# Graph network kernel: gathered rows handed on by group of four slots, norms in two parts, setup compares in two parts

### Which function is being tuned?

```python
# layer 0: two rounds of normalized neighbour sums
deg  = segment_sum(1, row); w = rsqrt(deg)[row] * rsqrt(deg)[col]
y = x
for _ in range(2): y = segment_sum(w[:, None] * y[col], row)
x = layernorm(x + y)
# layer 1: a gated message for every edge
gate = silu(edge_attr @ W1.T + b1) @ W2.T + b2
gate = gate + sum(emb[z[src]] * (emb[z[dst]] @ adaptW.T))
cw   = where(d < 6, 0.5 * (cos(pi * d / 6) + 1), 0)
msg  = gate * h[dst] * (cw * mult[dst])[:, None]
agg  = segment_sum(msg, src) / clip(segment_sum(mult[dst], src), 1e-8)
x = layernorm(x + layernorm(h + agg) * gamma + beta)
```

### What was edited?

The gathered rows are signalled, copied and multiplied for each group of four slots in place of each octet. The three norms go through node blocks 0 to 14 and 15 to 24 as two parts, ScalarE squares and makes two of the bf16 casts, h + beta is made once by GpSimd, and the output is stored in two parts. Setup's compares are made for 80 of the 162 matmuls and then for the other 82; the cutoff's argument is made by GpSimd and ScalarE; the first ranking step and the first hidden-layer matmul stand before the wait for the counts. The value that decides on overflow is loaded once by each engine.

```diff
+        many_of = {}
         def overflowing(engine):
-            engine.wait_ge(S["many_made"], 2)
-            return engine.If(engine.value_load(many_i[0:1, 0:1], min_val=0, max_val=OVER) > 0)
+            if engine not in many_of:
+                engine.wait_ge(S["many_made"], 2)
+                many_of[engine] = engine.value_load(many_i[0:1, 0:1], min_val=0, max_val=OVER)
+            return engine.If(many_of[engine] > 0)
...
+        HALVES = ((0, 15), (15, 25))
...
-            sp.wait_ge(S["out_made"], 1)
-            sp.dma_start(out.rearrange("(b p) f -> p b f", p=L), t_a[:, :, :]).then_inc(S["out_stored"], 16)
-            sp.wait_ge(S["out_stored"], 16)
+            for i, (lo, hi) in enumerate(HALVES):
+                sp.wait_ge(S["out_made"], i + 1)
+                sp.dma_start(out.rearrange("(b p) f -> p b f", p=L)[:, lo:hi, :], t_a[:, lo:hi, :]).then_inc(S["out_stored"], 16)
+            sp.wait_ge(S["out_stored"], 32)
...
+            pool.wait_ge(S["rows_made"], 1)
+            pool.wait_ge(S["blocks_made"], 2)
+            pool.wait_ge(S["weight_in"], 16)
+            row_step(nc.gpsimd.tensor_scalar(cut_f[0], w_sb[:, :], 1.0 / 12.0, None, ALU.mult))
+            row_step(nc.gpsimd.tensor_scalar(cut_f[1], cut_f[0], MAGIC, MAGIC, ALU.add, ALU.subtract))
+            row_step(nc.gpsimd.tensor_tensor(cut_f[2], cut_f[0], cut_f[1], ALU.subtract))
+            nc.gpsimd.tensor_scalar(cut_f[3], cut_f[2], 0.5, -0.5, ALU.min, ALU.max).then_inc(S["cut_arg"], 1)
...
             def multiply(m):
-                u, of = m % 2, len(octet(m)) * GROUP
-                pool.wait_ge(S["got_copied"], m + 1)
+                u = m % 2
                 wait(pool, S["added"], m - 1)
-                nc.gpsimd.tensor_tensor(prod[:, u, 0:of, :], got[:, u, 0:of, 0:EMB], got[:, u, 0:of, EMB:2 * EMB], ALU.mult).then_inc(S["prod_made"], 1)
+                for i, n in enumerate(octet(m)):
+                    mine = slice(GROUP * i, GROUP * i + GROUP)
+                    pool.wait_ge(S["got_copied"], n + 1)
+                    nc.gpsimd.tensor_tensor(prod[:, u, mine, :], got[:, u, mine, 0:EMB], got[:, u, mine, EMB:2 * EMB], ALU.mult).then_inc(S["prod_made"], 1)
...
+            pool.wait_ge(S["parts_made"], 8)
+            pool.wait_ge(S["gemb_in"], 32)
+            nc.gpsimd.tensor_tensor(x_sb[:, :, :], h_sb[:, :, :], beta_sb[:, :].rearrange("p (a f) -> p a f", a=1).to_broadcast([L, NB, FEAT]), ALU.add).then_inc(S["hb_made"], 1)
...
-            nc.scalar.activation(edge_f[:, 1, :], edge_f[:, 0, :], ACT.Sin).then_inc(S["cut_done"], 1)
+            nc.scalar.activation(cut_f[2], cut_f[3], ACT.Abs).then_inc(S["cut_abs"], 1)
+            act.wait_ge(S["cut_abs"], 1)
+            nc.scalar.activation(cut_f[0], cut_f[2], ACT.Copy, scale=-2.0 * float(np.pi), bias=float(np.pi) / 2).then_inc(S["cut_abs"], 1)
+            act.wait_ge(S["cut_abs"], 2)
+            nc.scalar.activation(cut_f[1], cut_f[0], ACT.Sin).then_inc(S["cut_done"], 1)
...
+            def square_and_root(v, nth):
+                for i, (lo, hi) in enumerate(HALVES):
+                    act.wait_ge(S["centered"], 2 * nth + i + 1)
+                    nc.scalar.activation(t_b[:, 0:NB * FEAT].rearrange("p (b f) -> p b f", f=FEAT)[:, lo:hi, :], v[:, lo:hi, :], ACT.Square).then_inc(S["squared"], 1)
+                for lo, hi in HALVES:
+                    root(lo, hi)
...
-            root()
+            square_and_root(h_sb, 0)
+            hm, rest_h = [t[:, 0:NB * FEAT].rearrange("p (b f) -> p b f", f=FEAT) for t in (t_b, t_c)]
+            t3b = t3.rearrange("p j (b w) -> p j b w", w=TW)
+            for i, (lo, hi) in enumerate(HALVES):
+                act.wait_ge(S["hm_made"], i + 1)
+                nc.scalar.activation(t3b[:, 0, lo:hi, 0:FEAT], hm[:, lo:hi, :], ACT.Copy).then_inc(S["hi3_made"], 1)
+            for i, (lo, hi) in enumerate(HALVES):
+                act.wait_ge(S["rest3_made"], i + 1)
+                nc.scalar.activation(t3b[:, 1, lo:hi, 0:FEAT], rest_h[:, lo:hi, :], ACT.Copy).then_inc(S["mid3_made"], 1)
...
             def copy_got(m):
-                u, of = m % 2, len(octet(m)) * GROUP
-                act.wait_ge(S["got_done"], m + 1)
-                wait(act, S["prod_made"], m - 1)
-                nc.scalar.activation(by_group(got[:, u, 0:of, :]), got_ps(m)[:, :, :, AW:GW], ACT.Copy).then_inc(S["got_copied"], 1)
+                u = m % 2
+                wait(act, S["prod_made"], 2 * (m - 1))
+                for i, n in enumerate(octet(m)):
+                    act.wait_ge(S["got_done"], n + 1)
+                    nc.scalar.activation(got[:, u, GROUP * i:GROUP * i + GROUP, :], got_ps(m)[:, i, :, AW:GW], ACT.Copy).then_inc(S["got_copied"], 1)
...
-            root()
-            root()
+            square_and_root(t_a, 1)
+            square_and_root(t_a, 2)
...
-            pe.wait_ge(S["blocks_made"], 2)
+            pe.wait_ge(S["blocks_made"], 1)
             src_flat, dst_flat = [which.rearrange("p b t -> p (b t)") for which in (src_by, dst_by)]
             for g in range(STRIDE):
+                if g == FIRST_G:
+                    pe.wait_ge(S["blocks_made"], 2)
...
+            pe.wait_ge(batch_in[0], 64)
+            nc.tensor.matmul(hid_ps, w1t_sb[:, :], attr_r[:, 0, :], start=True, stop=True).then_inc(S["hid_done"], 1)
...
+                if m == HALVES[0][1] // 2:
+                    pe.wait_ge(S["parts_made"], 8)
...
-                last.then_inc(S["got_done"], 1)
+                    last.then_inc(S["got_done"], 1)
...
-            for a, which in enumerate((src_by, dst_by)):
-                for b in range(NB):
-                    last = V.tensor_scalar(which[:, b, :], blk16[:, a, 0:CHUNKS], float(b), None, ALU.is_equal)
+            for cut in (slice(0, FIRST_G), slice(FIRST_G, STRIDE)):
+                for a, which in enumerate((src_by, dst_by)):
+                    for b in range(NB):
+                        last = V.tensor_scalar(which[:, b, :].rearrange("p (t g) -> p t g", g=STRIDE)[:, :, cut],
+                                               blk16[:, a, 0:CHUNKS].rearrange("p (t g) -> p t g", g=STRIDE)[:, :, cut], float(b), None, ALU.is_equal)
...
-            link(V.tensor_scalar(f[0], w_sb[:, :], 1.0 / 12.0, None, ALU.mult))
-            link(V.tensor_scalar(f[1], f[0], MAGIC, MAGIC, ALU.add, ALU.subtract))
-            link(V.tensor_tensor(f[2], f[0], f[1], ALU.subtract))
-            link(V.tensor_scalar(f[3], f[2], -1.0, 0.5, ALU.mult, ALU.min))
-            link(V.scalar_tensor_tensor(f[1], f[2], 0.5, f[3], ALU.min, ALU.max))
-            V.tensor_scalar(f[0], f[1], -2.0 * float(np.pi), float(np.pi) / 2, ALU.mult, ALU.add).then_inc(S["cut_arg"], 1)
             dve.wait_ge(S["cut_done"], 1)
-            link(V.tensor_scalar(f[2], f[1], 0.5, 0.5, ALU.mult, ALU.add))
+            link(V.tensor_scalar(f[2], cut_f[1], 0.5, 0.5, ALU.mult, ALU.add))
...
+            dve.wait_ge(S["rows_stored"], 32)
+            sort_step(0, 0, 0, 0, back=False, seen=False)
...
-                sort_step(it, k, odd, times, back=not (isinstance(it, int) and it == k == 0))
+                begun = it * RING + k if isinstance(it, int) else 2
+                sort_step(it, k, odd, times, front=begun > 0, back=begun > 1)
+                if begun == 0:
+                    sort_step(0, 1, 0, 0, front=False)
...
+            def center(i, lo, hi, v):
+                link(V.tensor_reduce(n1[:, 2, lo:hi], v[:, lo:hi, :], AX.X, ALU.add))
+                link(V.tensor_scalar(n1[:, 3, lo:hi], n1[:, 2, lo:hi], 1.0 / FEAT, None, ALU.mult))
+                V.tensor_tensor(v[:, lo:hi, :], v[:, lo:hi, :], nb(n1[:, 3, :])[:, lo:hi, :], ALU.subtract).then_inc(S["centered"], 1)
+            def spread(i, lo, hi):
+                dve.wait_ge(S["squared"], norms[0] + i + 1)
+                link(V.tensor_reduce(n1[:, 2, lo:hi], tb3[:, lo:hi, :], AX.X, ALU.add))
+                V.tensor_scalar(n1[:, 0, lo:hi], n1[:, 2, lo:hi], 1.0 / FEAT, LN_EPS, ALU.mult, ALU.add).then_inc(S["root_arg"], 1)
+            def scaled(i, lo, hi, v):
                 roots[0] += 1
                 dve.wait_ge(S["root_done"], roots[0])
-                link(V.reciprocal(n1[:, 3, :], n1[:, 1, :]))
-                link(V.tensor_tensor(v3, v3, nb(n1[:, 3, :]), ALU.mult))
-
-            for i, (first, at, of) in enumerate(LAST_SUMS):
+                link(V.reciprocal(n1[:, 3, lo:hi], n1[:, 1, lo:hi]))
+                return V.tensor_tensor(v[:, lo:hi, :], v[:, lo:hi, :], nb(n1[:, 3, :])[:, lo:hi, :], ALU.mult)
...
+            def node_rows(i, lo, hi):
+                scaled(i, lo, hi, h_sb).then_inc(S["h_made"], 1)
+                dve.wait_ge(S["h_made"], i + 1)
+                V.tensor_tensor(tb3[:, lo:hi, :], h_sb[:, lo:hi, :], nb(mult_sb[:, :])[:, lo:hi, :], ALU.mult).then_inc(S["hm_made"], 1)
+            def first_rest(i, lo, hi):
+                dve.wait_ge(S["hi3_made"], i + 1)
```

(198 more changed lines are left out.)

### What does the profiler show before the change?

The page is one execution under the profiler, slowest core; times in us unless marked ns, Lnnn a source line. Parts: engine busy times, 40 slices in busy tenths (PEclk is TensorE's granted clock), DMA queues, the critical chain, the costliest instruction groups (busy, mean ns, idle before and its releaser), DMA issues. The chain is left out here.

```text
span 1762.2 us, 64042 instructions
## 1 busy us (share of the span) xinstructions
PE 1371.5 (78%) x21084; PEld 1149.0 (65%) x21084; DVE 1500.9 (85%) x6494; ACT 1130.0 (64%) x2289; POOL 1143.1 (65%) x1191
## 2 busy tenths in 40 slices
PE   4877777787877777787788787789948888888880
PEld 4654666666666656566666666688847878878770
DVE  9787999999999999999999999922268888888895
ACT  0232878878788778778887787774026666666660
POOL 7177777777777777777777777760016666666660
PEclk9999988888898898989888888899969999999995
DMA  6599556666566665555555555494748888888851
GB/s 249 176 319 302 156 172 188 178 199 196 175 186 189 195 187 184 171 171 175 163 170 162 176 170 158 158 363 182 263 142 242 245 242 244 243 244 241 245 165 14
DMA packets 277873, 352.55 MB, mean 200 GB/s; under 512 B 46280, under 2 KB 243034, under 8 KB 277716
## 3 DMA queue, kind: packets, MB, share of 16 engines
q1 hardware_dynamic: 243396, 294.40, 54.8%
q10 hardware_dynamic: 7200, 33.95, 5.2%
q0 software_dynamic: 27120, 22.03, 4.3%
HBM read 208.86 MB, written 141.34 MB: 199 GB/s over the span
## 5 line engine op out<-in xcount | busy, mean ns | idle before, releaser
L687 POOL DMA_INDIRECT records<-rec_r,pos_r x810 | 814.7, 1006 | 287.6 <-issue 230.5
L769 ACT ACTIVATE edges_or_nodes<-banks 128x1024 fp8e4<-128x1024 bf16 x325 | 315.1, 1023 | 13.6 <-PE banks L961 13.3
L1056 PE MATMUL banks<-edges_or_nodes,arena 125*128 125x81 bf16 x3900 | 261.3, 201 | 72.3 <-DVE banks L1527 46.1
L953 PE MATMUL banks<-keys_or_work 128*128 128x128 bf16 x1300 | 181.1, 297 | 163.4 <-DVE keys_or_work L1351 157.7
L953 PEld LDWEIGHTS banks<-keys_or_work 128*128 128x128 bf16 x1300 | 135.1, 120 | 259.0 <-DVE keys_or_work L1351 251.7
L1273 DVE SCALAR_TENSOR_TENSOR same<-brow_r,room_r,earlier 128x128 bf16<-128x128 f16 x810 | 274.6, 339 | 0.0
L1056 PEld LDWEIGHTS banks<-edges_or_nodes,arena 125*128 125x128 fp8e4 x3900 | 204.5, 96 | 101.5 <-DVE banks L1527 74.5
L1351 DVE TENSOR_TENSOR keys_or_work<-iota_g,kcur 128x1024 bf16<-128x1024 bf16 x325 | 213.1, 697 | 56.8 <-DVE pos_r L1326 25.1
L1059 PE MATMUL banks<-arena 125*128 125x32 bf16 x3900 | 252.0, 178 | 0.0
L793 ACT ACTIVATE rec_r<-banks,rec_r 128x48 f32<-128x48 f32 x810 | 172.4, 305 | 118.6 <-PE banks L934 118.3
L702 POOL TENSOR_TENSOR room_or_got<-room_or_got 128x256 f32<-128x256 f32 (+1 forms) x163 | 118.5, 727 | 193.4 <-ACT room_or_got L828 193.4
(11 more groups left out here) (211 smaller groups left out, 2740.2 us busy)
## 6 DMA issues: line engine op xcount, KB each, us to landing
arena<-ones_dram SPq DMA_DIRECT2D x325, 192.0 KB, 2.9
ones_dram<-edges_or_nodes SPq DMA_DIRECT2D x162, 384.0 KB
records<-blank ACTq DMA_DIRECT2D x50, 663.0 KB, 9.8
arena<-records SPq DMA_DIRECT2D x325, 102.0 KB, 3.1
brow_r<-bucket_dram SPq DMA_DIRECT2D x162, 160.0 KB
edges_or_nodes<-records SPq DMA_DIRECT2D x54, 465.0 KB
arena<-adj_dram SPq DMA_DIRECT2D x28, 832.0 KB, 7.6
adj_dram<-keys_or_work SPq DMA_DIRECT2D x162, 128.0 KB
```

The lines of the kernel that those rows point to most:

```text
L687: pool.indirect_dma_start(reach, bass.IndirectOffsetOnAxis(ap=pos_r[:, r, c:c + 1], axis=0), rec_r[:, r, c, :], None).then_inc(stored[r], 16)
L769: nc.scalar.activation(wide_s[:, k, p, GROUP * LANES:], turned_ps(p), ACT.Copy, saturate=False).then_inc(S["turn_copied"], 1)
L953: last = nc.tensor.matmul(counts_ps[:, PAIR_G * p + t // 2, :], hot[:, 2 * k + p, 1, :, t // 2 + t % 2 * 2], hot[:, 2 * k + p, 0, :, t // ...
L1056: nc.tensor.matmul(got_ps(m)[:, i, t, 0:TW], hot_t[0:L, u, 1, t, :], t3[:, p, j * TW:(j + 1) * TW], start=(p == 0), stop=(p == 2), skip_gr ...
```

### What were the times without the change?

| | |
|---|---|
| time, median of 3 runs | 1767.55 us (1766.49 to 1768.19) |
| the profiled execution: its time, its span | 1763.91 us, 1762.2 us |
| PE, PEld busy | 1371.5 us (78%), 1149.0 us (65%) |
| DVE busy | 1500.9 us (85%) |
| ACT, POOL busy | 1130.0 us (64%), 1143.1 us (65%) |
| gather stage, 1320 to 1680 us | DVE busy 316.44, PE 316.67, ACT 228.97, POOL 233.49 us; DMA share 0.83, granted clock 1.00 |
| setup, 0 to 50 us | DVE busy 47.49, PE 26.19, POOL 32.20 us |

### Did it help?

Run time went up by 1.8%.

The changed kernel takes 1802.24 us (median of 5 runs, 1792.21 to 1803.49) against 1767.55 us before (1764.43 to 1769.06): a ratio of the runs of 1.0182, with a 95% interval of 1.0158 to 1.0205 (the two medians alone give 1.0196). It is slower by 35 us where 40 us less was forecast. The profiled execution took 1792.21 us, with a span of 1790.5 us; it is the shortest of the five, and the 10 us to the median stand in no trace.

The account below looks back on a forecast made before the run. The prediction took the gather stage to be bound by a loop of waits, not one engine. Gains of 25 us there, 6 in norms, 7 in setup and 2 in overflow tests made 40 us: 1728 us, range 1711 to 1747.

Parts of the forecast that it names:

- The strongest way to the other side: Gather stage: one more in-order ScalarE or GpSimd instruction an octet lengthens the loop, about 1782 us; slower had chance 0.04.
- Setup, forecast at 7 us gained: Setup: pair matmuls start after about half the compares, first ranking step fills VectorE's 6.12 us wait, cutoff leaves VectorE; 7 us.
- The gather stage, forecast at 25 us: Gathering node rows per octet: shorter copy and product tail cuts VectorE's waits, counted as 25 us gained.
- The bound that the forecast set: Gather stage: VectorE can take back little more than the 29.1 us for which it waits before its first sum.
- The norms, forecast at 6 us: Norms: squares, beta addition, casts and last copy leave VectorE, 9 us; added instructions take back some 3, leaving 6.
- The 2 us counted for overflow tests: Overflow tests that no longer reload a value, counted as 2 us gained.

### Why was the prediction wrong?

The forecast was 1728 us, 40 us faster; measured were 1802.24 us against 1767.55, 35 us slower. The strongest way to the other side that it named, a longer loop in the gather stage, did not happen.

**The main cause, which no term of the sum had: where VectorE's rolled loop stands in its program.** The change puts 44 instructions and one more wait ahead of the sort's loop. From its new place every jump back leaves VectorE idle for 2.2 us at the loop's first instruction (49.1 us in 22 jumps), and each pass loads about five packets of code of 8.2 KB, where the kernel before loads one in 600 us; with what follows from it a pass takes 42.3 us in place of 39.7, and the loop 56.3 us more. That it is the place alone, two runs show. With 44 never executed instructions ahead of the loop the kernel before, otherwise untouched, went from 1761.45 to 1818.69 us and shows the same 22 waits (51.0 us). With 468 such instructions, which put the loop some 512 behind its old place, the changed kernel went to 1743.49 us and shows none. That what VectorE waits for is code is read from the packets: they come pass by pass in the two kernels that stall, one or two of them within each wait, while the four kernels without the stall move one packet each from 300 to 900 us. The step that failed is the one that was not written down: that code which the diff doesn't change runs as before. It was put at nothing without a reason, because the loop's instructions are the same.

The Trainium skill says of this, in its page "Runtime: NRT & Kernel Launch", section "Instruction fetch mechanics", that a taken branch whose target isn't in the window of code that an engine holds forces a fetch of the target before execution goes on. The trace agrees: a packet of code starts within each of the 22 waits of 2.2 us. The kernel before shows the other side: no wait at the jump, and one packet of code between 300 and 900 us.

**Setup, forecast at 7 us gained, cost 7.4 us.** Here the term was wrong in sign. The sum counted the 6.12 us for which VectorE waited for the pair matmuls and took it that compares in two parts cost what they cost before. They took 27.0 us in place of 16.1, for two reasons, which the trace tells apart. Where nothing holds them up, a half compare starts every 0.19 us and a whole one every 0.28, so two halves cost a third more: 4.6 us over all. The other 6.3 us are long compares beside GpSimd's instructions: 12 of the 100 halves took 8.3 us more than the rest would have, 3 of the 50 whole ones 2.0 us. The pair matmuls, which were to start earlier, started at 26.64 us in place of 25.06, and the counts at 67.33 in place of 61.42. With whole compares, on top of the moved loop, the compares took 16.1 us again, GpSimd's two passes beside them 17.6 us in place of 6.0, and the time fell by another 9.4 us to 1734.07. So the shape of the compare decides which of the two engines is held up; why was not tested. Even then the early start of the first ranking step bought little: the rolled loop began at 213.26 us against 211.71 before, of which some 3.7 us are the longer jump over the added instructions. That leaves about 2 us gained, no more than the 2.4 us by which the same setup code differed between two executions (211.71 us in the kernel before, 209.28 in the one with 44 added instructions).

**The gather stage, forecast at 25 us, gained 23.9.** The step, that the first group's copy and product run under the second group's matmuls, held. What stands behind the last matmul is the half copy (384 ns) and the half product (455 ns), an octet takes 2.38 us in place of 2.52, and VectorE's wait for the products fell from 29.1 us to 12.7 in 143 octets. The bound that the forecast set, that VectorE can take back little more than it waits, was kept and not reached; the 25 us were a choice below that bound and not a sum of rows, so the closeness of the number is in part luck.

**The norms, forecast at 6 us, gained 3.6 us in the first and 4.7 us in the last two with the store**, 8.3 in all. The 2 us counted for overflow tests rest on no row; they lie in a stage that became shorter by 3.2 us, and no run separates them from the rest of it.

So the terms that were written down were right to some 3 us but for setup, and moving the loop gives back a gain of 18 us (0.9893 of the kernel before), 27 us with whole compares as well (0.9836). A reader of the profile could have asked one thing more: the diff changes the number of VectorE's instructions ahead of a loop with 23 passes of 39.7 us, and a stall of 2.2 us in each is worth more than all that the change could gain.

What stays open: how the place decides. A pass of the loop is 314 records of VectorE's trace long, waits and register steps counted. It stalls 44 and 45 behind its old place and not at the old place, 129 or 513 behind it; which places in between stall was not tried.

### What carries over to other kernels?

When instructions are added or removed ahead of a rolled loop, look at the first instruction of the loop in the profile after. Here idle time that no other engine and no transfer ended ("issue" in the profile), as often as the loop jumped, together with packets of the instruction queue inside the loop, went with the loop's place and with nothing else. It was told from a fault of the change by adding instructions that are never executed, and undone in the same way: 57 us lost in the kernel before, and the changed kernel brought from 1.0182 to 0.9893 of the kernel before, at the price of one longer jump (3.5 us more over 468 added instructions, nothing more over 84). And before work is split in two to start something earlier, read what half of it costs, and beside which other engine it will run: here two halves cost a third more than the whole, more again was lost beside GpSimd, and the earlier start was gone.

### What was not expected of the hardware?

44 VectorE instructions that are never executed made the kernel 57.2 us slower (a ratio of 1.0315), through 22 waits of 2.3 us. Jumping once over an untaken branch with 468 added instructions kept VectorE idle for 5.0 us, with 84 added ones or none for 1.2 to 1.5 us. A bf16 compare of 128 x 400 or 410 elements in five runs took 268 ns (median) where one of 128 x 810 without gaps took 359 ns. Beside the whole compares one GpSimd pass over 128 x 810 f32 took 14.68 us; beside the halves the same pass took 3.02 us, and 12 of the halves took 0.82 to 1.66 us.
